# One transformer block on one core: attention output placed by transfers, experts chosen per quad, and the shared expert's products moved between scatters

**Profiler page.** How to read it: one execution, slowest core, us unless ns; L and a number is a source line. 1 busy time by engine, 2 the same in 40 slices (tenths; PEclk the granted TensorE clock), 3 DMA queues, 4 the chain that set the end, 5 groups by cost and what they waited for, 6 DMA issues and landing times. The chain is left out here.

```text
span 1258.1 us, 21693 instructions
## 1 busy us (share of the span) xinstructions
PE 1039.5 (83%) x7794; PEld 511.5 (41%) x7795; DVE 850.0 (68%) x1173; ACT 725.6 (58%) x1435; POOL 489.0 (39%) x592
## 2 busy tenths in 40 slices
PE   1999999999999999999999999979892008999600
PEld 0433334443334343334343333348751007777500
DVE  3669888889888889887888899417382004445355
ACT  0148777778777778777777788833241002333235
POOL 5523342433532523533433440003126764555544
PEclk7669999999999999999999999989797558999955
DMA  5222331231430331430321331028102224444266
GB/s 145 42 35 61 94 61 50 70 60 37 113 65 31 69 74 39 102 82 31 69 64 49 65 80 42 2 62 280 29 4 71 96 101 139 151 138 149 93 197 203
DMA packets 66203, 105.21 MB, mean 84 GB/s; under 512 B 11840, under 2 KB 48064, under 8 KB 66112
## 3 DMA queue, kind: packets, MB, share of 16 engines
q1 hardware_dynamic: 50752, 61.94, 18.6%
q0 software_dynamic: 15360, 42.04, 11.8%
HBM read 36.76 MB, written 33.63 MB: 56 GB/s over the span
## 5 line engine op out<-in xcount | busy, mean ns | idle before, releaser
L454 DVE TENSOR_REDUCE negmax<-maxima_ps 128x1 f32<-128x1024 f32 x512 | 624.9, 1224 | 122.7 <-PE maxima_ps L290 119.4
L405 ACT ACTIVATE probs<-scores_ps 128x512 f32<-128x512 f32 x1024 | 557.2, 597 | 100.6 <-PE scores_ps L275 57.7
L290 PE MATMUL maxima_ps<-k_st,q_st 48*128 48x512 f32 x1024 | 374.5, 455 | 22.3 <-DMA k_st<-part 18.6
L275 PE MATMUL scores_ps<-q_st,k_st 50*128 50x512 f32 x1024 | 376.6, 447 | 0.0
L308 PE MATMUL acc_ps<-probs,v_sb 128*32 128x256 f32 x4096 | 328.7, 393 | 9.0 <-ACT acc_sb L412 8.6
L275 PEld LDWEIGHTS scores_ps<-q_st,k_st 50*128 50x128 f32 x1024 | 156.5, 186 | 203.3 <-ACT probs L405 158.8
L523 POOL DMA_DIRECT2D q_st<-part x192 | 96.0, 508 | 237.7 <-PE scores_ps L275 224.7
L290 PEld LDWEIGHTS maxima_ps<-k_st,q_st 48*128 48x128 f32 x1024 | 153.9, 189 | 33.9 <-issue 22.0
L308 PEld LDWEIGHTS acc_ps<-probs,v_sb 128*32 128x32 f32 x4096 | 81.7, 108 | 195.7 <-issue 115.6
L1059 ACT ACTIVATE gate<-bank 128x128 f32<-128x128 f32 x80 | 22.2, 277 | 150.1 <-PE bank L1002 150.1
L993 PE MATMUL bank<-idn,rows 128*128 128x128 f32 x160 | 31.4, 279 | 87.7 <-DMA rows<-rows_dram 87.4
(11 more groups left out here) (125 smaller groups left out, 947.7 us busy)
## 6 DMA issues: line engine op xcount, KB each, us to landing
q_st<-part POOLq DMA_DIRECT2D x192, 64.0 KB, 4.5
rows_dram<-blank POOLq DMA_DIRECT2D x16, 642.5 KB, 3.6
rows<-rows_dram SPq DMA_DIRECT2D x20, 514.0 KB, 3.8
k_st<-part SPq DMA_DIRECT2D x64, 128.0 KB, 5.1
routed<-out_dram SPq DMA_DIRECT2D x16, 512.0 KB, 6.1
swapped<-raw SPq DMA_DIRECT2D x60, 128.0 KB, 2.0
xt_sb<-in_x_t SPq DMA_DIRECT2D x4, 1024.0 KB, 5.0
k_st<-part SPq DMA_DIRECT2D x64, 64.0 KB, 5.2
```

Of the source, the lines that this page charges most:

```text
L275: nc.tensor.matmul(out[:, :], k_st[w % 2][base:base + ROWS + M_ROWS, n % 2, s % KT * P:(s % KT + 1) * P].bitcast(F32R), q_st[w % 2][base:b ...
L290: mm = nc.tensor.matmul(maxima_ps[n % GROUP_RING][:, kh * HALF:(kh + 1) * HALF], q_st[w % 2][base:base + ROWS, qt // 4, j % 2, qt % 4 * P: ...
L405: nc.scalar.activation(probs[t % PROBS][:, n, :], scores_ps[at["score", t, n] % RING][:, :], ACT.Exp, scale=SCALE).then_inc(bank_freed, 1)
L454: nc.vector.tensor_reduce(negmax[m // KT][:, group_head(m, i), m // 2 % 4:m // 2 % 4 + 1], maxima_ps[n % GROUP_RING][:, :], AX.X, ALU.max, ...
```

**Starting point.**

| | us |
|---|---|
| median of 3 runs | 1260.28 (1259.13 to 1260.78) |
| the profiled execution's own time | 1259.91 |
| its span in the profile | 1258.1 |
| VectorE busy in the span | 850.0 (68%) |
| ScalarE busy | 725.6 (58%) |
| TensorE matmul busy (modelled ends) | 1039.5 (83%) |
| GpSimd busy | 489.0 (39%) |
| VectorE's maxima (L454), 512 of them | 624.9 busy, 122.7 idle before |
| ScalarE's exponentials (L405), 1024 of them | 557.2 busy, 100.6 idle before |
| start of the last half's copy of accumulators (end of attention) | 830.15 |
| first and last addition of projection and input (VectorE L719) | 845.74, 892.98 |
| slots computed (L1153) | 933.94 |
| first scatter issued (POOL L933) | 951.45 |
| first load of routed rows issued | 1036.70 |

**Reference program.**

```python
att = jnp.einsum('bhqd,bhkd->bhqk', q, k) * scale          # q, k rotated
out = jnp.einsum('bhqk,bhkd->bhqd', softmax(att), v) @ w_proj
x = layernorm(x + out)
scores = sigmoid(x @ gate_w)
_, selected = top_k(scores + expert_bias, 2)
top = scores[selected] / (scores[selected].sum(-1) + 1e-20)
shared = silu(x @ shared_gate) * (x @ shared_up) @ shared_down
routed = sum over e of comb[:, e] * (silu(g_e) * u_e @ down_e)   # g_e, u_e = split(x @ gate_up_e)
x = layernorm(x + shared + routed)
```

**Change tried.** The accumulators of a half are copied to one of two buffers, and 8 transfers on SyncE's queue move each head's 16 value rows to the transposed output `attn_t` and its 16 rows of sums (the sums now repeated over 16 rows, since `v_sb` holds 1.0 in all spare columns) to `sums`. For each pair of units VectorE inverts the sums, 128x512 twice, and GpSimd multiplies. The transposes, their slot in the maxima's buffers and the two VectorE operations per half go. Two value tiles are projected into one bank. In the next stage the sorting copies, the transposes of the attention output and their copies go; the choice of experts moves there, per quad, four quads behind the norm. In the MoE stage GpSimd multiplies two quads of the shared expert before the scatters and the other six between the scatters of the second choice, and TensorE counts first.

```diff
-V_AT = [7, 10, 11, 12]
+V_AT = [7, 11]
-def turned_at(t):
-    return t > KT and t % KT == 1
+def divided_at(t):
+    return t > KT and t % KT == KT // 2 and (t // KT - 1) // 2 % 2 == 1
...
+            def place_out(half):
+                u, h = half // 2, half % 2
+                b, c = u // GROUPS, u // 2 % 2
+                cols = slice(h * HALF, (h + 1) * HALF)
+                sp.wait_ge(acc_copied, half + 1)
+                if u >= 4:
+                    sp.wait_ge(normalised, (u // 2 - 2) * 2 + h + 1)
+                for j in range(HG):
+                    to = (u % 2 * HG + j) * HD
+                    sp.dma_start(attn_t[to:to + HD, b, c, cols], acc_sb[h][j * VW:j * VW + HD, :]).then_inc(moved[h], 16)
+                    sp.dma_start(sums[c][to:to + HD, cols], acc_sb[h][j * VW + HD:(j + 1) * VW, :]).then_inc(moved[h], 16)
...
                 if u + 1 < UNITS:
                     load_k_stack(u + 1)
+                if u > 0:
+                    place_out(2 * u - 1)
...
+                place_out(2 * u)
...
             def project_v(b, tile):
-                for k in range(2):
-                    last = nc.tensor.matmul(out[:, 0:D], xt_sb[:, k, tile * P:(tile + 1) * P], ...)
+                for n in range(2):
+                    for k in range(2):
+                        last = nc.tensor.matmul(out[:, n * D:(n + 1) * D], xt_sb[:, k, (2 * tile + n) * P:(2 * tile + n + 1) * P], ...)
...
-            def turn_out(half):
-                n = at["out", half]
-                pe.wait_ge(group_freed, n - (GROUP_RING - 1))
-                pe.wait_ge(acc_copied, half + 1)
-                for q in range(4):
-                    last = nc.tensor.transpose(maxima_ps[n % GROUP_RING][:, q * P:(q + 1) * P], acc_sb[:, q * P:(q + 1) * P], eye_f[:, :])
-                last.then_inc(group_filled, 1)
...
-            def normalise(half):
-                ...
-                nc.vector.reciprocal(recip[half % 2][:, :, :], out4[:, :, :, HD]).then_inc(recip_done, 1)
-                dve.wait_ge(recip_done, half + 1)
-                ...
+            def invert(half):
+                u, h = half // 2, half % 2
+                cols = slice(h * HALF, (h + 1) * HALF)
+                dve.wait_ge(moved[h], (u + 1) * MOVED)
+                nc.vector.reciprocal(sums[u // 2 % 2][:, cols], sums[u // 2 % 2][:, cols]).then_inc(inverted, 1)
...
-                if turned_at(t):
-                    normalise(t // KT - 1)
+                if divided_at(t):
+                    invert(t // KT - 1)
...
+            def normalise(pair):
+                b, c = pair // 2, pair % 2
+                for h in range(2):
+                    cols = slice(h * HALF, (h + 1) * HALF)
+                    pool.wait_ge(inverted, pair * 2 + h + 1)
+                    nc.gpsimd.tensor_tensor(attn_t[:, b, c, cols], attn_t[:, b, c, cols], sums[c][:, cols], ALU.mult)\
+                        .then_inc(normalised, 1)
...
+            def choose(g):
+                ...
+                then(nc.vector.tensor_tensor(biased[:, :, :], scores3, per_tile(bias_sb[:, :]), ALU.add))
+                for k in range(2):
+                    then(nc.vector.tensor_reduce(best[:, :], biased[:, :, :], AX.X, ALU.max))
+                    then(nc.vector.tensor_tensor(marks[:, :, :], biased[:, :, :], wide(best[:, :]), ALU.is_equal))
+                    then(nc.vector.tensor_tensor(marks[:, :, :], marks[:, :, :], per_tile(falling[:, :]), ALU.mult))
+                    then(nc.vector.tensor_reduce(best[:, :], marks[:, :, :], AX.X, ALU.max))
+                    then(nc.vector.tensor_tensor(choice.chosen[:, k, of_quad, :], per_tile(falling[:, :]), wide(best[:, :]), ALU.is_equal))
+                    if k == 0:
+                        then(nc.vector.scalar_tensor_tensor(biased[:, :, :], ...))
+                nc.vector.tensor_tensor(choice.both_b[:, of_quad, :], ...).then_inc(chosen_done, 1)
+
+            for g in range(QUADS + 4):
+                if g < QUADS:
+                    normalise(g)
+                if g >= 4:
+                    choose(g - 4)
...
-            for q in range(QUADS):
+            for q in range(2):
                 multiply(q)
             pool.wait_ge(slots_set, 1)
...
                 for t in range(TILES):
+                    if k == 1 and t % 4 == 0 and t // 4 + 2 < QUADS:
+                        multiply(t // 4 + 2)
                     nc.gpsimd.indirect_dma_start(rows_dram, ...)
```

More of the change, by code:

```diff
@@ L156, in attention @@
         negmax_t = sb("negmax_t", [M_ROWS * HG * 4, P])
-        acc_sb = sb("acc_sb", [P, HALF])
-        recip = [sb(f"recip{p}", [P, 4, HG]) for p in range(2)]
+        acc_sb = [sb(f"acc_sb{p}", [P, HALF]) for p in range(2)]
+        sums = [sb(f"sums{c}", [P, L]) for c in range(2)]
         ids = sb("ids", [P, ROUTED_TILES], U32)
@@ L194, in attention @@
         acc_copied = sem("acc_copied")
-        recip_done = sem("recip_done")
+        moved = [sem(f"moved{h}") for h in range(2)]
+        inverted = sem("inverted")
+        normalised = sem("normalised")
         block = ctx.enter_context(nc.Block())
@@ L324, in project_v @@
                 out = bank(at["v", b, tile])
-                for k in range(2):
-                    last = nc.tensor.matmul(out[:, 0:D], xt_sb[:, k, tile * P:(tile + 1) * P],
-                                            w_sb[:, k, :, 2 * HG * HD:3 * HG * HD], start=(k == 0), stop=(k == 1))
+                for n in range(2):
+                    for k in range(2):
+                        last = nc.tensor.matmul(out[:, n * D:(n + 1) * D], xt_sb[:, k, (2 * tile + n) * P:(2 * tile + n + 1) * P],
+                                                w_sb[:, k, :, 2 * HG * HD:3 * HG * HD], start=(k == 0), stop=(k == 1))
                 last.then_inc(bank_filled, 1)
@@ L409, in copy_acc @@
                 act.wait_ge(pv_done, (half + 1) * KT)
-                if half > 0:
-                    act.wait_ge(group_filled, at["out", half - 1] + 1)
-                nc.scalar.copy(acc_sb[:, :], acc_ps[:, :]).then_inc(acc_copied, 1)
+                if half >= 2:
+                    act.wait_ge(moved[half % 2], half // 2 * MOVED)
+                nc.scalar.copy(acc_sb[half % 2][:, :], acc_ps[:, :]).then_inc(acc_copied, 1)
             for c in range(2):
@@ L484, in _ @@
                 first_rope(h)
-            for t in range(-LEAD, ALL_STEPS + 2):
+            for t in range(-LEAD, ALL_STEPS + KT):
                 r = t + LEAD
@@ L535, in _ @@
             for p in range(2):
-                nc.gpsimd.memset(v_sb[p][:, :, :, :], 0.0).then_inc(v_cleared, 1)
+                nc.gpsimd.memset(v_sb[p][:, :, :, HD:VW], 1.0).then_inc(v_cleared, 1)
             load_q_stack(0)
-            pool.wait_ge(v_cleared, 2)
-            for p in range(2):
-                nc.gpsimd.memset(v_sb[p][:, :, :, HD:HD + 1], 1.0).then_inc(v_cleared, 1)
             for p in range(2):
@@ L550, in _ @@
                     load_q_stack(u + 1)
+                if u >= 2 and u % 2 == 0:
+                    normalise(u // 2 - 1)
                 if u + 2 < UNITS:
@@ L571, in in_turn, with attention_norm_router @@
         emit(j, j % slots, lambda l, j=j: j - l < n)
-def attention_norm_router(nc, x, w_proj, gate_w, eye, attn, x1, x1_t, router, load_shared, load_gate_up, load_down):
+def attention_norm_router(nc, x, w_proj, gate_w, eye, attn, x1, x1_t, router, choice, bias, before, iota_dram, result_ids,
+                          load_shared, load_gate_up, load_down):
     with ExitStack() as ctx:
@@ L584, in sem @@
             return ctx.enter_context(nc.semaphore(name))
-        attn_t_ps = ps("attn_t_ps", [P, QUAD * D])
-        proj_ps = ps("proj_ps", [P, QUAD * D])
+        attn_t = attn[:, :].rearrange("p (b c t) -> p b c t", b=B, c=2)
+        proj_ps = [ps(f"proj_ps{p}", [P, QUAD * D]) for p in range(2)]
         x1_t_ps = ps("x1_t_ps", [P, QUAD * D])
         logits_ps = ps("logits_ps", [P, QUAD * EXPERTS])
-        ident = sb("ident", [P, P])
         wp_sb = sb("wp_sb", [P, 2, D])
@@ L594, in attention_norm_router @@
         half_power = sb("half_power", [P, QUAD])
-        attn_q = [sb(f"attn_q{p}", [P, QUAD, D]) for p in range(2)]
         x_q = [sb(f"x_q{p}", [P, QUAD, D]) for p in range(2)]
-        attn_t = [sb(f"attn_t{p}", [P, QUAD * D]) for p in range(2)]
-        summed = sb("summed", [P, QUAD, D])
+        summed = [sb(f"summed{p}", [P, QUAD, D]) for p in range(2)]
         stats = sb("stats", [P, QUAD, 6])
@@ L602, in attention_norm_router @@
         rstd = sb("rstd", [P, QUAD])
+        bias_sb = sb("bias_sb", [P, EXPERTS])
+        falling = sb("falling", [P, EXPERTS])
+        biased = sb("biased", [P, QUAD, EXPERTS])
+        best = sb("best", [P, QUAD])
+        marks = sb("marks", [P, QUAD, EXPERTS])
         small = sem("small")
+        inputs = [sem(f"inputs{p}") for p in range(2)]
         power_set = sem("power_set")
[L606 to L609, removed]
```

(159 more changed lines are left out.)

100 lines of the change are left out of this document (23 added, 77 removed).

**Outcome.** Run time went up by 4.8%.

The kernel takes 1321.43 us (median) against 1259.7 us: slower by a ratio of 1.0479 (95% interval 1.044 to 1.0517). The four executions took 1317.4, 1318.45, 1324.41 and 1338.38 us; the ratio leaves out the last, which ran in a slower state (mean granted clock of TensorE 0.84, against 0.852 to 0.858). The profile is of the one of 1318.45 us, its span is 1316.6 us. The forecast was 1274 us with a range of 1247 to 1298; the time lies 23 us above the range.

A forecast was written before the change was run, and what follows sets the result against it. The prediction took VectorE to set the pace in attention, with ScalarE hardly shorter. Its terms were attention 9 us slower, the way to the next stage 6 slower, the rest 1 faster: 1260 + 9 + 6 - 1, about 1274 us, range 1247 to 1298.

The forecast's parts named there:

- The long reciprocals stop VectorE for 49 us, of which 8 hide: Attention: 14 of 16 reciprocals, 3.5 us each, stop VectorE 49 us; some 8 hide where it waits for query and key projections.
- The old divisions and the paired value projections give back 36 us: Attention: removing VectorE's divisions, about 1.27 us each, gives back 33 us, and pairing the value projections 3 more.
- Some transfers may come late, 4 us: Attention: transfers for every second reciprocal start behind the key stack's eight on the same queue, costing 4 us.
- The way from attention to the next stage grows by 6 us: Last accumulator copy to first addition: transfers, reciprocal and GpSimd product add about 10, lost transposes return 3 to 4.
- Choosing per quad and moving the products gains 1 us: Behind the first addition: scatters start some 11 us sooner, six products between them take back 10; net 1 us faster.
- The direction: Whole kernel: slower than before, about 1274 us against 1260, with chance 0.72 of slower.
- The forecast's strongest case for a gain: Reciprocals hide in VectorE's waits or cost half per column, all turns come back: about 1245 us; chance of faster 0.22.

**Why the prediction was wrong.**

The main cause of the slowdown is TensorE's clock. The change puts sixteen reciprocals of 3.35 us on VectorE; eight of them stand in attention where TensorE has nothing else to do, and TensorE waits 2.4 us for one of the two maxima buffers, which VectorE empties. At each of the eight the granted clock falls to 1.2 GHz for 7 to 24 us, 130 us in all. At that clock a step with its two maxima takes 4.32 us instead of 2.46, so, as an estimate, 130 us hold the work of 74 and lose 56 us. Attention ended 53.7 us later than before; all else that the change does to attention comes to about nothing. With the same reciprocals cut in four, and nothing else changed, the kernel took 1257.9 us instead of 1321.4. With the reciprocals whole, and eight useless products to keep TensorE at work beside them, it took 1267.3 us, and in the profiled execution attention ended 56.0 us sooner than in the changed kernel. The page "TensorE: Matmul & The Clock Gate" of the Trainium skill says in its section "HAM oscillation — how this bites in real kernels" that a TensorE which has to wait between bursts of matmuls is throttled again and starts the next burst slow; the traces agree in kind: the lower clock came with 14 of 15 waits of 2.2 to 2.4 us (eight in the changed kernel, six of seven in the kernel before with reciprocals added). The waits in that section are longer ones, for transfers. Here shorter waits, for VectorE, were enough, though the section's rule would allow them; the measurement decides.

Point by point:

- "The long reciprocals stop VectorE for 49 us, of which 8 hide": this is the step that failed. The duration was right, 3.5 us forecast and 3.35 measured. But I charged it to VectorE alone, as if TensorE would lose the same microseconds and go on as before. The forecast had no term for what TensorE's clock does after a wait; the term is some 56 us.
- Apart from the clock, the same step was too dear, 41 us after what hides. TensorE waits only for the part of a reciprocal that two full maxima buffers don't cover: 2.4 of 3.35 us in a plain step and 0.5 beside a projection, 22 us for the fourteen.
- "The old divisions and the paired value projections give back 36 us": this looks too high. In the run with added products, whose clock stayed up, attention ended 2.3 us sooner than before, although TensorE spent some 15 us on the products and 7 waiting. If each of these counts in full, an estimate, the change gives back about 24 us. No run has this part alone.
- "Some transfers may come late, 4 us": no. VectorE waited for them only behind the last maxima, never between them.
- "The way from attention to the next stage grows by 6 us": it grew by 15. The eight transfers, the reciprocal and the product added 9.5 us (10 forecast), and the lost transposes gave back 3.2 us (3 to 4 forecast). What was missing is the 8.9 us between GpSimd's last product and the next stage, where 0.3 us stood before. With the last products on VectorE instead, the kernel was 9.1 us faster (1248.8 against 1257.9 us, both with the reciprocal in four).
- "Choosing per quad and moving the products gains 1 us": it gained 10.5. The six products between the scatters cost 11.1 us, as forecast (10). But the first scatter comes 21.6 us sooner after the first addition, not 11. 16.3 us of this is GpSimd's products, which had kept the first scatter 17.5 us behind the computed slots (933.94 to 951.45); now it comes 1.2 us behind them (997.32 to 998.51). The other 5.3 us is the slots coming sooner: the way from the first addition to the start of the MoE stage, now with the choice in it, grew from 62.7 to 71.6 us, and the way from there to the slots shrank from 25.6 to 11.4. This is read from the two traces; no run has this part alone.
- The direction was right by luck. Without the two terms that it lacked, the clock and GpSimd's late end, its own parts as the traces show them come to a gain: 2.3 us in attention, a loss of some 6 on the way to the next stage, and 10.5 us gained behind it, as an estimate 6 us faster than before. The forecast's strongest case for a gain, 1245 us if the reciprocals hid or were cheap, names a real possibility for a reason that wasn't in it: with the reciprocal in four and the last products on VectorE the change gives 1248.8 us, 0.8% faster than before.

**What to carry to other kernels.**

A stall is priced by every engine that it stops, and TensorE's price has a second part: after a wait of some 2 us its clock may fall to half, and the steps that follow are slow for longer than the wait (here 7 to 24 us). So a long operation on the engine that empties TensorE's buffers is cut into pieces no longer than the buffers can carry, or put where TensorE has other work. The busy share doesn't show any of this (TensorE was 100% busy in the slow stretches); the row of the granted clock does, and it is the first one to compare when a trace gets longer without more work in it.

**What the runs showed of the hardware.**

- The clock doesn't fall after every wait. With reciprocals added to the kernel before in steps without a projection, one of seven waits of 2.23 us had no effect. With them beside a projection TensorE waited 0.58 to 1.24 us; the three longest (0.72, 0.94 and 1.24) came with short stretches at 1.2 GHz and the four shortest with none; of the fourteen waits in the changed kernel with useless products added on TensorE, thirteen of 0.47 us or less and one of 0.92, none did. What else decides was not tried.
- The stretches end after unequal times (7 to 24 us) for the same work. The changed kernel's times spread too, from 1317.4 us at a mean granted clock of 0.856 to 1338.4 at 0.84, while with the reciprocals in four pieces and the last products on VectorE they lie within 1 us.
- A reciprocal of f32 costs VectorE 3.35 us for 128x512, 6.5 ns a column, and 0.94 us for 128x128, where a product of 128x512 in SBUF takes 0.6 to 0.7.
- When GpSimd is the last engine to work in a stage, the next one starts late: 8.9 us after a 128x512 product in the changed kernel, and the same with the reciprocals in four pieces or with the useless products added; 11.1 us after the last scatter of the MoE stage, before and after. With VectorE last, and GpSimd long done, it was 0.3 and 0.6 us. What GpSimd does in that time, no trace shows.
